# Attention rounds: block-diagonal keys and values written by DMA, one normalising operation, rounds in another order and unrolled

### Which function is being tuned?

```python
q = (x @ Wq.T).reshape(b, n, H, D, 2).transpose(0, 1, 4, 2, 3).reshape(b, n, 2 * H, D) * scale
k = (x @ Wk.T).reshape(b, n, H, D, 2).transpose(0, 1, 4, 2, 3).reshape(b, n, 2 * H, D)
v = (x @ Wv.T).reshape(b, n, H, 2 * D).transpose(0, 2, 1, 3)
att = jnp.einsum('bnqd,bnkd->bnqk', q, k)
att = jax.nn.softmax(jnp.nan_to_num(att).astype(jnp.float32), axis=-1)
lam = jnp.exp(jnp.sum(lq1 * lk1)) - jnp.exp(jnp.sum(lq2 * lk2)) + LAMBDA_INIT
att6 = att.reshape(b, n, 2, H, 2, H)
att2 = att6[:, :, 0, :, 0, :] - lam * att6[:, :, 1, :, 1, :]
out = jnp.einsum('bnah,bhnd->bnad', att2, v)
out = _rmsnorm(out) * (1.0 - LAMBDA_INIT)
return out.reshape(b, n, d) @ Wo.T + bo
```

### What does the change do?

Keys and values are no longer multiplied by a mask. Kbd and Vbd are zeroed once in each half by GpSimd, and SP then copies the blocks of each round into place from SBUF to SBUF: 4 DMAs for the keys and 8 for the values, 32 KB and 16 KB each. The scale D ** -0.5 moves into the copy of the queries. Both kinds of weights are divided by their sums by one GpSimd operation of 1024 elements per partition. TensorE's order in a round becomes scores of j + 1, combine of j - 1, turning of j - 2, values of j - 1, and VectorE takes the sums of round j - 1 between two steps of round j. The clamp of the row maxima by FMAX becomes a minimum over a second column. All hardware loops around the attention and the MLP are written out.

```diff
-    QK = area1[:].rearrange("p (n t d) -> p n t d", n=2 * NH, t=TH)
+    QK = area1[:].rearrange("p (n q d t) -> p n q d t", n=2 * NH, q=4, t=4)
-    Kbd = c.sb("Kbd", [P, 2, G8, P], ctx=own)
+    Kbd = c.sb("Kbd", [P, 2, 4, G8, NH], ctx=own)
     Qs = c.sb("Qs", [P, 2, G8, NH], ctx=own)
-    Vbd = c.sb("Vbd", [P, 2, TH, P], ctx=own)
+    Vbd = c.sb("Vbd", [P, 2, G8, TH, DV], ctx=own)
     T = c.sb("T", [P, 2, 4 * G8, NH], ctx=own)
-    mx = c.sb("mx", [P, 2, 4 * G8], ctx=own)
-    Z = c.sb("Z", [P, 2, 2, 4 * G8], ctx=own)
+    top = c.sb("top", [P, 4 * G8, 2], ctx=own)
+    mx = c.sb("mx", [P, 4 * G8], ctx=own)
+    Z = c.sb("Z", [P, 2, 4 * G8], ctx=own)
...
+        @block.sync
+        def _(sp):
+            def spread_k(i, s):
+                for t in range(4):
+                    sp.dma_start(Kbd[t::4, s, t], KT[t::4, i * G8:(i + 1) * G8, :]).then_inc(k_spread[s], 16)
+            def spread_v(i, s):
+                for G in range(G8):
+                    at = slice(16 * G, 16 * G + 16)
+                    sp.dma_start(Vbd[at, s, G], VT[at, i, :, :]).then_inc(v_spread[s], 16)
+            sp.wait_ge(blank, 2 * h + 2)
+            emptied_wait(sp, V0 - 2, h)
+            emptied_wait(sp, V0 - 1, h)
+            for i in range(2):
+                spread_k(i, i)
+            emptied_wait(sp, O0 - 2, h)
+            emptied_wait(sp, O0 - 1, h)
+            for i in range(2):
+                spread_v(i, i)
+            for i in range(2, GB):
+                sp.wait_ge(s_ready, upto(i - 2))
+                spread_k(i, i % 2)
+                sp.wait_ge(pv_ready, upto(i - 2))
+                spread_v(i, i % 2)
...
+                if n == 1:
+                    order.did(pool.memset(top[:], FMAX))
+                    pool.memset(Kbd[:], 0.0).then_inc(blank, 1)
+                    pool.memset(Vbd[:], 0.0).then_inc(blank, 1)
...
-            def spread_v(i, s):
-                pool.tensor_tensor(Vbd[:, s].rearrange("p t (G d) -> p t G d", d=DV),
-                                   VT[:, bass.ds(i, 1), :, :].rearrange("p g t d -> p (g t) d").unsqueeze(2).broadcast_to([P, TH, G8, DV]),
-                                   c.maskV[:].unsqueeze(1).unsqueeze(3).broadcast_to([P, TH, G8, DV]),
-                                   ALU.mult).then_inc(vbd_ready, 1)
-            emptied_wait(pool, O0 - 2, h)
-            c.hold(pool, *emptied_by(O0 - 1, h))
+            pool.wait_ge(empty_a, h * ACTS + emptied(O0 - 2))
+            pool.wait_ge(empty_d, h * DVES + emptied(O0 - 1))
             pool.memset(attT, 0.0).then_inc(padded, 1)
-            for i in range(2):
-                spread_v(i, i)
             def normalize(i, s):
-                pool.wait_ge(rz_ready, h * GB + i + 1)
-                pool.wait_ge(cp_ready, h * GB + i + 1)
-                pool.tensor_tensor(PN[:, s, 1], T[:, s, :, H_:NH],
-                                   Z[:, s, 1, :].unsqueeze(2).broadcast_to([P, 4 * G8, H_]),
-                                   ALU.mult).then_inc(norm1_ready, 1)
-            def do_round(i, s, more):
-                if more or s == 0:
-                    normalize(i + 1, 1 - s)
-                if more:
-                    pool.wait_ge(pv_ready, h * GB + i + 1)
-                    spread_v(i + 2, s)
+            for i in range(GB):
+                normalize(i, i % 2)
...
+            for j in range(GB + 3):
+                if 0 <= j - 1 < GB:
+                    exponent(j - 1, (j - 1) % 2)
+                if 0 <= j - 2 < GB:
+                    take_att(j - 2, j % 2)
+                if 0 <= j - 3 < GB:
+                    take_o(j - 3, (j - 3) % 2)
+                if 0 <= j - 2 < GB:
+                    take_pv(j - 2, j % 2)
+                if j + 2 < GB:
+                    take_q(j + 2, j % 2)
...
             def scores(i, s):
-                pe.wait_ge(kbd_ready, h * GB + i + 1)
+                pe.wait_ge(k_spread[s], (h * GB // 2 + i // 2 + 1) * 64)
+                pe.wait_ge(q_ready, upto(i))
+                if i:
+                    pe.wait_ge(s_free, upto(i - 1))
...
+            def weigh(i, s):
+                pe.wait_ge(v_spread[s], (h * GB // 2 + i // 2 + 1) * 128)
+                pe.wait_ge(att_ready, upto(i))
+                if i >= 2:
+                    pe.wait_ge(o_ready, upto(i - 2))
+                for t in range(TH):
+                    r, j = t // 4, t % 4
+                    last = pe.matmul(PV[s][NH * j:NH * (j + 1), r * P:(r + 1) * P], attT[:, s, t, :], Vbd[:, s, :, t, :],
+                                     start=True, stop=True)
+                last.then_inc(pv_ready, 1)
             scores(0, 0)
-            pe.wait_ge(s_free, h * GB + 1)
-            scores(1, 1)
-            combine(0, 0)
-            rounds(pe, do_round)
+            for j in range(GB + 2):
+                if j + 1 < GB:
+                    scores(j + 1, (j + 1) % 2)
+                if 0 <= j - 1 < GB:
+                    combine(j - 1, (j - 1) % 2)
+                if 0 <= j - 2 < GB:
+                    turn_o(j - 2, j % 2)
+                if 0 <= j - 1 < GB:
+                    weigh(j - 1, (j - 1) % 2)
...
-            def spread_k(i, s):
-                dve.tensor_tensor(Kbd[:, s].rearrange("p g (t n) -> p g t n", t=4),
-                                  KT[:, bass.ds(i * G8, G8), :].unsqueeze(2).broadcast_to([P, G8, 4, NH]),
-                                  c.maskK[:].unsqueeze(1).unsqueeze(3).broadcast_to([P, G8, 4, NH]),
-                                  ALU.mult).then_inc(kbd_ready, 1)
...
+            def clamp(i, s):
+                dve.wait_ge(s_ready, upto(i))
+                if i >= 2:
+                    dve.wait_ge(norm_ready, upto(i - 2))
                 flat = T[:, s].rearrange("p (r g) n -> p r (g n)", r=4)
-                at = h * (8 + 2 * GB) + 8 + 2 * i
-                dve.wait_ge(s_ready, h * GB + i + 1)
-                dve.wait_ge(norm1_ready, h * GB + i + 1)
-                dve.tensor_scalar(flat, SC, 0.0, -FMAX, ALU.min, ALU.max).then_inc(dve_order, 1)
-                dve.wait_ge(dve_order, at + 1)
+                dve.tensor_scalar(flat, SC, 0.0, -FMAX, ALU.min, ALU.max).then_inc(clamped, 1)
+            def lower(i, s):
+                flat = T[:, s].rearrange("p (r g) n -> p r (g n)", r=4)
+                dve.wait_ge(clamped, upto(i))
                 dve.scalar_tensor_tensor(flat, SC, 0.0, flat, ALU.max, ALU.add).then_inc(s_free, 1)
-                dve.wait_ge(s_free, h * GB + i + 1)
-                dve.tensor_reduce(mx[:, s], T[:, s], AX.X, ALU.max).then_inc(dve_order, 1)
-                dve.wait_ge(dve_order, at + 2)
-                dve.tensor_scalar(mx[:, s], mx[:, s], FMAX, None, ALU.min).then_inc(c.clamped, 1)
-                dve.wait_ge(c.clamped, h * GB + i + 1)
-                dve.scalar_tensor_tensor(T[:, s], T[:, s], FMAX, mx[:, s].unsqueeze(2).broadcast_to([P, 4 * G8, NH]),
+                dve.wait_ge(s_free, upto(i))
+                dve.tensor_reduce(top[:, :, 0], T[:, s], AX.X, ALU.max).then_inc(top_ready, 1)
+                dve.wait_ge(top_ready, upto(i))
+                dve.tensor_reduce(mx[:], top[:], AX.X, ALU.min).then_inc(mx_ready, 1)
+                dve.wait_ge(mx_ready, upto(i))
+                dve.scalar_tensor_tensor(T[:, s], T[:, s], FMAX, mx[:].unsqueeze(2).broadcast_to([P, 4 * G8, NH]),
                                          ALU.min, ALU.subtract).then_inc(t_ready, 1)
-                if more:
-                    spread_k(i + 2, s)
-                dve.wait_ge(e_ready, h * GB + i + 1)
-                dve.tensor_reduce(Z[:, s, 0], T[:, s], AX.X, ALU.add).then_inc(c.summed, 1)
-                dve.wait_ge(c.summed, h * GB + i + 1)
-                dve.reciprocal(Z[:, s, 1], Z[:, s, 0]).then_inc(rz_ready, 1)
-                dve.wait_ge(rz_ready, h * GB + i + 1)
-                dve.wait_ge(cp_ready, h * GB + i + 1)
-                dve.tensor_tensor(PN[:, s, 0], T[:, s, :, 0:H_],
-                                  Z[:, s, 1, :].unsqueeze(2).broadcast_to([P, 4 * G8, H_]),
-                                  ALU.mult).then_inc(norm0_ready, 1)
-            rounds(dve, do_round)
+            def sums(i, s):
+                dve.wait_ge(e_ready, upto(i))
+                if i >= 2:
+                    dve.wait_ge(norm_ready, upto(i - 2))
+                dve.tensor_reduce(Z[:, s], T[:, s], AX.X, ALU.add).then_inc(summed, 1)
+                dve.wait_ge(summed, upto(i))
+                dve.reciprocal(Z[:, s], Z[:, s]).then_inc(rz_ready, 1)
+            dve.wait_ge(blank, 2 * h + 1)
+            for j in range(GB + 1):
+                if j < GB:
+                    clamp(j, j % 2)
+                if j:
+                    sums(j - 1, (j - 1) % 2)
+                if j < GB:
+                    lower(j, j % 2)
...
-        with nc.Fori(0, HALVES) as h:
+        for h in range(HALVES):
```

(111 more changed lines are left out.)

25 lines of the change are left out of this document (6 added, 19 removed).

### Where does the old version spend its time?

The page is one execution under the profiler, slowest core; times in us unless marked ns, Lnnn a source line. Parts: engine busy times, 40 slices in busy tenths (PEclk is TensorE's granted clock), DMA queues, the critical chain, the costliest instruction groups (busy, mean ns, idle before and its releaser), DMA issues. The chain is left out here.

```text
span 1593.2 us, 24994 instructions
## 1 busy us (share of the span) xinstructions
PE 1154.6 (72%) x9261; PEld 916.5 (58%) x9262; DVE 981.5 (62%) x1508; ACT 549.3 (34%) x907; POOL 461.0 (29%) x312
## 2 busy tenths in 40 slices
PE   6779788979478466657976856666698555799980
PEld 5657578979437454545963645455498223566650
DVE  4875666474774999656647399985663645222226
ACT  3554344343234233236412323223552111233320
POOL 0220311030341555401103155550210442244432
PEclk9899898989789777787998877779799555999995
DMA  6600000000000000010000000000100810111116
GB/s 229 191 0 0 0 4 1 1 1 1 1 0 1 1 0 0 1 56 0 1 3 0 1 1 0 0 0 7 50 1 5 312 51 29 37 56 59 59 46 211
DMA packets 38288, 56.56 MB, mean 36 GB/s; under 512 B 3716, under 2 KB 31108, under 8 KB 37956
## 3 DMA queue, kind: packets, MB, share of 16 engines
q1 hardware_dynamic: 33416, 44.34, 8.3%
q0 software_dynamic: 3744, 10.23, 2.0%
q10 hardware_dynamic: 1056, 1.05, 0.2%
HBM read 42.07 MB, written 13.53 MB: 35 GB/s over the span
## 5 line engine op out<-in xcount | busy, mean ns | idle before, releaser
L1027 ACT COPY at_area<-at_work 128x512 f32<-128x512 f32 (+1 forms) x144 | 83.5, 627 | 181.2 <-PE at_work L1167 76.9
L986 POOL TENSOR_TENSOR at_Vbd<-at_area,maskV 128x2048 f32<-128x2048 f32 x32 | 119.2, 3727 | 0.0
L1978 DVE TENSOR_TENSOR moe_a<-moe_up,moe_b 128x512 f32<-128x512 f32 x39 | 27.0, 692 | 102.9 <-PE moe_up L1914 102.9
L1001 POOL TENSOR_TENSOR at_area<-at_T,at_Z 128x512 f32<-128x512 f32 x32 | 49.9, 1560 | 137.3 <-DVE at_Z L1301 137.3
L1914 PE MATMUL moe_up<-moe_w,moe_hsT 128*128 x156 | 77.7, 621 | 0.6 <-ACT moe_hsT L1948 0.6
L1167 PE MATMUL at_work<-combine,at_area 128*64 128x64 f32 x512 | 29.6, 298 | 63.6 <-POOL at_area L1001 63.6
L1933 PE MATMUL moe_dn<-moe_w,moe_aT 128*128 x312 | 73.8, 379 | 0.8 <-ACT moe_aT L1956 0.8
L1933 PEld LDWEIGHTS moe_dn<-moe_w,moe_aT 128*128 128x128 f32 x312 | 59.2, 190 | 25.2 <-issue 19.2
L45 PE MATMUL ml_f<-ml_hT,ml_w 128*128 128x512 f32 x128 | 54.6, 426 | 25.0 <-DVE ml_hT L52 25.0
L45 PE MATMUL ml_f<-ml_w,ml_rT 128*128 128x256 f32 x256 | 71.7, 280 | 0.0
L47 PE MATMUL ml_f<-ml_w,ml_rT 128*128 128x256 f32 x256 | 71.5, 279 | 0.0
(11 more groups left out here) (298 smaller groups left out, 3527.0 us busy)
## 6 DMA issues: line engine op xcount, KB each, us to landing
moe_w<-in_moe_w SPq DMA_DIRECT2D x16, 512.0 KB, 9.7
ml_place<-in_w SPq DMA_DIRECT2D x4, 1024.0 KB, 7.5
h_dram<-moe_hrow SPq DMA_DIRECT2D x8, 512.0 KB, 2.9
moe_y<-y_dram SPq DMA_DIRECT2D x4, 1024.0 KB, 9.2
out<-X SPq DMA_DIRECT2D x8, 512.0 KB, 2.9
wmod<-in_wmod SPq DMA_DIRECT2D x2, 1536.0 KB, 10.4
X<-in_x SPq DMA_DIRECT2D x6, 512.0 KB, 8.8
rows<-mod_rows_dram SPq DMA_DIRECT2D x1, 3072.0 KB, 12.8
```

What stands on the lines that cost most here:

```text
L986: pool.tensor_tensor(Vbd[:, s].rearrange("p t (G d) -> p t G d", d=DV), VT[:, bass.ds(i, 1), :, :].rearrange("p g t d -> p (g t) d").unsqu ...
L1001: pool.tensor_tensor(PN[:, s, 1], T[:, s, :, H_:NH], Z[:, s, 1, :].unsqueeze(2).broadcast_to([P, 4 * G8, H_]), ALU.mult).then_inc(norm1_re ...
L1027: return act.copy(out, in_)
```

### What were the times without the change?

| | |
|---|---|
| time, median of 3 runs | 1597.49 us (1596.1 to 1600.13) |
| the profiled execution's own time | 1595.14 us |
| its span in the trace | 1593.2 us |
| busy share of the span | TensorE 72%, VectorE 62%, ScalarE 34%, GpSimd 29% |
| 940 to 1040 us (rounds of the second half): VectorE busy | 97.74 us of 100 |
| the same stretch: TensorE matmul, ScalarE, GpSimd busy | 64.57, 29.48, 57.09 us |
| the same stretch: mean granted TensorE clock | 0.73 of full speed |

### Faster or slower?

The edit cost 8.4% of the run time.

With the change the kernel takes 1733.33 us (median of 4 runs, 1726.03 to 1737.5) against 1597.51 us before. The ratio is 1.0843, with a 95% interval of 1.0801 to 1.0886: slower by 8.4%. The profiled execution took 1730.74 us, its span is 1728.7 us against 1593.2, so 135.5 us more.

The account below looks back on a forecast made before the run. TensorE's work, 12 SP issues and one landing were taken to bound a round: 6.5 + 5.2 + 1.6 = 13.3 us, 4.0 more than before. 1597.5 + 104 + 9 gave 1710 us, range 1640 to 1775.

Parts of the forecast that it names:

- The loop: In a round, 12 SP issues and one landing fall uncovered between the value matmuls of i - 3 and the next scores.
- 6.5 us of TensorE work: TensorE's own work for a round, from combine to the end of the scores, read from the profile before.
- 12 issues of 0.43 us: SP's DMA issues in a round, each holding the sequencer for 0.43 us; 12 make 5.2 us.
- a landing of 1.6 us: Time for the DMA data to land before the scores, priced at 1.6 us for 16 KB.
- The row that priced the issue: The profile row [rows 2] from which a small DMA was said to hold the sequencer for 0.43 us.
- 104 us: Loss over the rounds: 13 rounds of each half, each 4.0 us longer, 2 x 13 x 4.0.
- The nine microseconds for the clearing and the clock: Added for clearing two tiles on GpSimd between normalisation steps and a lower clock under a half-idle TensorE: 9 us.
- VectorE's work at 6.9 us a round: VectorE's 9.31 us round loses key spreading and one division, leaving 7.4 us, perhaps 6.9 with a shorter maxima operation.
- the other side: Short issues let keys land under VectorE's work; 6.9 us sets the round, 1520 us; chance of faster by over 0.3%: 0.08.
- issues of some 0.05 us: Length of a DMA issue on SP that would be wanted for anything near the 1520 us case.
- a shorter operation there: VectorE's small operation on the maxima gets shorter, taking the round from 7.4 to perhaps 6.9 us.

### Why was the prediction right?

The forecast was 1710 us, slower, with a range of 1640 to 1775; measured were 1733.33 us against 1597.51.

- **The main cause** was that each round's keys are issued by SP behind the values of the round before, and those may go only when the value matmuls have read their buffer. TensorE wants the keys directly after those matmuls. So 12 DMA issues and one landing fall into a gap of TensorE: before the scores of the 13 steady rounds of each half it stood idle for 8.8 to 9.9 us (9.0 in the mean), and a round took 14.78 us in the first half and 15.13 in the second, against 9.31 before. 13 x 5.47 + 13 x 5.82 = 147 us, which is the measured loss of 136 us and a little more; outside these rounds the two stretches are 7 us shorter than before, and the rest of the program 4. One edit shows the cause: with the keys issued ahead of the values, the same DMAs and bytes, the kernel took 1562.07 us.
- **It is issues that cost, not bytes.** With half the bytes in the same 12 DMAs the kernel took 1732.53 us. With 8 more issues in a round and the same bytes the wait grew from 8.86 to 13.91 us and the kernel took 1907.59 us.
- **The loop was foreseen, its size was too small.** The prediction added 6.5 us of TensorE work, 12 issues of 0.43 us and a landing of 1.6 us to a round of 13.3 us. TensorE's part was 5.9 us. An issue took 0.59 us, and 0.62 from start to start, so 12 of them 7.5 us and not 5.2; this is the term that was mis-sized. The keys were usable 1.3 us after the last issue had ended. 5.9 + 7.5 + 1.3 makes the 14.8 us that were measured, but for rounding. The row that priced the issue was a load of a small constant, the nearest row there was.
- **The total came closer than its terms.** For the rounds 104 us were forecast and 139.8 measured, 36 too few; for the rest of the program 9 us more were forecast and 4.3 less measured, 13 too many. The two errors offset each other in part, and that the sum was only 23 us off is to that extent luck.
- **The nine microseconds for the clearing and the clock.** The clearing of the two tiles does hold VectorE up: in the fastest version (keys issued by ScalarE's queue), moving it ahead of the normalisation saved 9.1 us. The granted TensorE clock was 0.70 and 0.67 of full speed over the rounds against 0.74 and 0.72 before, means that lie between its levels of 1.2 and 2.4 GHz. Behind an idle of 8.85 us the scores ran at 0.50, the lower level, and took 2.25 us; in the fastest version, where TensorE idled for 1.42 us before them, they ran at full clock and took 1.36. TensorE's part of a round still came out shorter than estimated. Written-out loops gave some 7 us back (the kernel before with nothing else changed: 1591.4 us), which the prediction left out. Outside the rounds the program is 4.3 us shorter and not 9 longer; how these parts make up the 4.3 was not measured.
- **The gain that was there.** The prediction put VectorE's work at 6.9 us a round, and the other side at 1520 us if the keys landed in time, for which it wanted issues of some 0.05 us. By its own sum such issues would still leave 6.5 + 0.6 + 1.6 = 8.7 us a round. What reached that side was another order and a second queue, with issues as long as before: with the keys on ScalarE's queue and the values on SP's a round took 6.6 us and the kernel 1512.0 us; with the clearing moved as well, 1502.86 us. So the change's parts are good, and its order of issues spoils them.
- **What the prediction missed** is that GpSimd was not free in the kernel before: its spreading of the values held a VectorE step on 32 elements in each steady round, 0.90 us against 0.18 where GpSimd ran nothing. The prediction counted on a shorter operation there, and not on the end of a hold. In the changed order the same spreading costs more. With order, division and written-out loops kept and both spreadings done by mask again, the kernel took 1615.48 us, and a larger VectorE step was held for 2.8 us a round. With only the values spread by mask on GpSimd it took 1581.71 us, and 1507.02 with that operation cut into four. Taking the values off GpSimd is worth more than GpSimd's busy share shows. With the values by DMA and the keys by mask the kernel took 1537.16 us.

### What carries over to other kernels?

A queue that issues in order passes on every wait: a transfer that is needed at once must not stand behind one that waits for a late buffer, and the double buffer in SBUF does nothing against that. Price a small DMA by its issues (count them for a round, times the measured duration of one), and give what is urgent a queue of its own. Before GpSimd is called idle, look for VectorE operations that end just after a GpSimd operation.

### What did the runs show of the hardware?

- A DMA of 16 or 32 KB from SBUF to SBUF held the issuing queue for 0.59 us on SP in the median (0.62 us from one to the next after the change, 0.74 for the values when SP issued without a break) and for 0.62 us on ScalarE's; one of 8 KB cost no less. From issue to landing took 1.8 us (median), with 8 KB 1.7. The Trainium skill's DMA: Bandwidth & Descriptors, section Rules for kernel authors, says that spreading DMAs over several queues does not help bandwidth and saves only issue time. On issue time the trace agrees: 1562.07 us with all 12 on SP, the keys first, and 1512.0 us with the 4 of the keys on ScalarE's queue. On bandwidth these runs say nothing: the DMA engines were busy for 0.07 of the rounds' time after the change.
- Some VectorE operations that met a GpSimd operation were held until that one ended: a step with two inputs in SBUF took 4.01 us instead of 1.22 beside a GpSimd multiplication of 3.60 us, four operations with one tensor input took 6.37 us instead of 1.38 beside GpSimd clearing two tiles (1.81 and 3.51 us), and a step on 32 elements took 0.90 us in the kernel before, 0.32 when GpSimd's operation was cut into four and 0.18 with GpSimd idle. VectorE's reductions beside GpSimd's multiplication kept their 1.22 us (at 594.37 us in the kernel before), a step with one of its two inputs in PSUM also (593.11 us), and four operations with two inputs in SBUF kept their 1.67 us beside the clearing. The profile counts a held operation as busy. The Trainium skill's SBUF — State Buffer, section Who interferes with whom, tells of a port pair that the two engines share, which one instruction holds for its whole length; it names VectorE operations with two SBUF inputs (against a GpSimd operation that reads SBUF, not one that only writes), and `tensor_scalar` in its two-port mode, as those that need it, and reductions as those that never do. The trace agrees in what was held and what was not; in which mode a `tensor_scalar` ran it does not show.
- Cutting GpSimd's operation let VectorE in after one piece (1.50 us for the step), and the next piece then waited for VectorE (2.02 us against 1.04). That was worth 75 us where VectorE's next operation was not held (1581.71 us against 1507.02), and nothing in the kernel before, where the next operation met the last piece (1597.95 us).
